# Splitting every step of layer 1, the first level of the part sums by DMA, and another tail, in a DLRM tower

### What does this kernel compute?

```python
def cin(e, filters):          # e: (512, 32 fields, 32), gathered from 32 tables by ids
    prev, outs = e, []
    for W in filters:         # (32*32 -> 128), then (32*128 -> 128)
        z = einsum('bhd,bmd->bhmd', e, prev).reshape(b, h * m, d)
        prev = relu(einsum('bpd,pn->bnd', z, W[0]))
        outs.append(prev)
    return sum(concatenate(outs, axis=1), axis=-1)        # (512, 256)

h = concatenate([cin(e, (filter_0, filter_1)), dense_ctx], axis=1)     # (512, 272)
h = maximum(h @ W_top1 + b_top1, 0)                                    # 512 wide
h = maximum(h @ W_top2 + b_top2, 0)                                    # 256 wide
y = h @ W_top3
```

### What does the change do?

All four full steps of layer 1 are split into high and low and go through PE as three split products; before, two of them did and two were plain fp32. ACT makes two more high copies and POOL two more low differences in each chunk. DVE writes the half step in slot 4 instead of 8 and step 3 in slot 8; the turn of a later chunk's fields is up to three slots earlier. The first level of the part sums is no POOL instruction any more: POOL issues two accumulating DMAs per pair of tiles, which add the upper half of a tile's parts to its lower half within SBUF, and then does the two smaller levels. The addition of the two halves of a chunk's sums moves from ACT and DVE to POOL, and the rectification from DVE to ACT.

In the tail, the last two tiles are summed by one reduction each on DVE, while POOL and ACT sum the earlier tiles. The 16 dense rows of the tower are split in advance into high and low copies stacked on the 128 partitions, so that one pass per output group replaces an fp32 product. The second part of the first dense layer is done for three blocks, and then for the last block.

```diff
-TREE = 3
-LEFTS = 2
+TREE = 2
...
-SPLIT = (1, 2)
-DVE_PAIR = {0: (1,), 4: (2, 3), 8: (0,), 12: (4,)}
+SPLIT = (1, 2, 3, 4)
...
+DVE_PAIR = {0: (1,), 4: (2, 0), 8: (3,), 12: (4,)}
 PAIR_ORDER = [step for steps in DVE_PAIR.values() for step in steps]
-ACT_PAIR_HIGH = {5: 1, 13: 2}
+ACT_PAIR_HIGH = {4: 1, 8: 2, 13: 3, 16: 4}
 ACT_HIGH16, DVE_LOW16 = 9, 12
-PE_PRODUCT = {17: 1, 19: 3, 21: 0, 23: 4, 24: 2}
+PE_PRODUCT = {17: 1, 19: 2, 21: 3, 22: 0, 24: 4}
 PRODUCT_ORDER = list(PE_PRODUCT.values())
...
-ACT_TURN, PE_TURN, ACT_TURNED = 1, 6, 8
-
-ACT_LEFT, DVE_TOTAL, DVE_FOLD = 20, 24, 28
+ACT_TURN, PE_TURN, ACT_TURNED = 0, 4, 5
+
+ACT_TOTAL, DVE_FOLD = 20, 24
...
+        pair_low = [sb(f"pair_low_{i}", [P, COLS], FP32R) for i in range(STEPS - 1)]
+        raw = [sb(f"pair_{i}", [P, COLS]) for i in range(4)]
+        pair = [raw[i % 4][:] for i in range(STEPS - 1)]
         pair_high = {step: sb(f"pair_high_{step}", [P, COLS], FP32R) for step in SPLIT}
-        pair_low = {step: sb(f"pair_low_{step}", [P, COLS], FP32R) for step in SPLIT}
...
+            def add_halves(pair_no, q):
+
+                pool.wait_ge(act_prod, (pair_no + 1) * (2 * EACH))
+                pool.wait_ge(mac, (pair_no + 1) * (2 * MACS))
+                nc.gpsimd.tensor_tensor(mark[:], mark[:], mark[:], ALU.subtract)
+                width = EACH * HG * N2 // 2
+                for ab in range(2):
+                    nc.gpsimd.dma_start(parts[q][ab][:, 0:width], parts[q][ab][:, width:2 * width],
+                                        accum_op=ALU.add).then_inc(added[ab], 16)
+
             def sum_parts(chunk, pair_no, t):
 
                 tile = pair_no * 2 + t % 2
-                src, width, at = parts[t // 2 % 2][t % 2], EACH * HG * N2 // 2, 0
-                if t % 2 == 0:
-                    pool.wait_ge(act_prod, (pair_no + 1) * (2 * EACH))
-                    pool.wait_ge(mac, (pair_no + 1) * (2 * MACS))
-                for level in range(TREE):
-                    if level > 0:
-                        pool.wait_ge(tree, tile * TREE + level)
-                    if level == TREE - 1:
-                        dst = left[t // DC % LEFTS][:, t % DC, :, :].rearrange("p l n -> p (l n)")
-                        if t % DC == 0:
-                            pool.wait_ge(left_free, chunk + 1)
-                    else:
-                        dst = half[:, at:at + width]
-                    nc.gpsimd.tensor_tensor(dst, src[:, 0:width], src[:, width:2 * width],
-                                            ALU.add).then_inc(tree, 1)
-                    src, at, width = dst, at + width, width // 2
+                pool.wait_ge(added[t % 2], (pair_no + 1) * 16)
+                src = parts[t // 2 % 2][t % 2]
+                nc.gpsimd.tensor_tensor(half[t % 2][:], src[:, 0:512], src[:, 512:1024], ALU.add).then_inc(tree, 1)
+                pool.wait_ge(tree, tile * TREE + 1)
+                nc.gpsimd.tensor_tensor(left[:, t % DC, :, :].rearrange("p l n -> p (l n)"),
+                                        half[t % 2][:, 0:256], half[t % 2][:, 256:512], ALU.add).then_inc(tree, 1)
+
+            def sum_left(chunk):
+
+                pool.wait_ge(tree, (chunk + 1) * (DC * TREE))
+                pool.wait_ge(total_rectified, chunk + 1)
+                nc.gpsimd.tensor_tensor(total.rearrange("p (t n) -> p t n", t=DC), left[:, :, 0, :], left[:, :, 1, :],
+                                        ALU.add).then_inc(totalled, 1)
...
             def block_body(k, next_block, one_after):
-                for t in range(tiles if next_block else tiles - 1):
-
-                    if t % DC == DC - 1 and (next_block or t < tiles - DC - 1):
-                        pair_lows(k * CPB + t // DC + 2, (0,))
+                for t in range(0, tiles if next_block else tiles - 2, 2):
                     if t % DC == 0 and (next_block or t < tiles - DC):
-                        pair_lows(k * CPB + t // DC + 1, range(1, len(SPLIT)))
-                    sum_parts(k * CPB + t // DC, k * (tiles // 2) + t // 2, t)
...
+                    add_halves(k * (tiles // 2) + t // 2, t // 2 % 2)
+                    for s in (t, t + 1):
+                        if (next_block and s < rows_at) or (one_after and s > rows_at):
+                            for f in late[s]:
+                                gather(f)
+                    if t % DC == 2 and (next_block or t < tiles - DC - 2):
+                        pair_lows(k * CPB + t // DC + 2, (0, 1))
+                    for s in (t, t + 1):
+                        sum_parts(k * CPB + t // DC, k * (tiles // 2) + t // 2, s)
+                        if s % DC == DC - 1:
+                            sum_left(k * CPB + t // DC)
...
+            pool.wait_ge(tree, (PAIRS - 1) * (2 * TREE))
+            pool.wait_ge(total_rectified, CHUNKS)
+            nc.gpsimd.tensor_tensor(first_totals.rearrange("p (t n) -> p t n", t=2), left[:, 0:2, 0, :],
+                                    left[:, 0:2, 1, :], ALU.add).then_inc(totalled, 1)
+            pool.wait_ge(folded, CHUNKS - 1)
+            pool.wait_ge(z1_step, 2)
+            last_sums = sum2[:, BLOCKS - 1, :, :].rearrange("p t n -> p (t n)")
+            nc.gpsimd.tensor_tensor(two_sums, last_sums[:, 0:2 * N2], last_sums[:, 2 * N2:],
+                                    ALU.add).then_inc(last_tree, 1)
+            pool.wait_ge(total_rectified, CHUNKS + 1)
+            pool.wait_ge(last_tree, 1)
+            nc.gpsimd.tensor_tensor(two_sums, two_sums, first_relu, ALU.add).then_inc(last_tree, 1)
+            pool.wait_ge(last_tree, 2)
+            nc.gpsimd.tensor_tensor(one_sum, two_sums[:, 0:N2], two_sums[:, N2:], ALU.add).then_inc(last_tree, 1)
...
-        def act_left(act, c, u, pairs_before):
-
-            act.wait_ge(tree, (c + 1) * (DC * TREE))
+        def act_total(act, c, pairs_before):
+
+            act.wait_ge(totalled, c + 1)
             act.wait_ge(paired, pairs_before)
-            nc.scalar.copy(x4_bank[:].rearrange("p (t n) -> p t n", t=DC),
-                           left[u][:, :, 0, :]).then_inc(left_copied, 1)
+            nc.scalar.activation(x4_bank[:], total, ACT.Relu).then_inc(total_rectified, 1)
...
-        def dve_total(dve, c, u):
-
-            dve.wait_ge(left_copied, c + 1)
-            half_total = x4_bank[:].rearrange("p (t n) -> p t n", t=DC)
-            nc.vector.tensor_tensor(half_total, half_total, left[u][:, :, 1, :], ALU.add).then_inc(left_free, 1)
-
-        def dve_fold(dve, c, k, total):
-
-            dve.wait_ge(left_free, c + LEFTS + 1)
-            s2 = sum2[:, bass.ds(k, 1), :, :].rearrange("p o t n -> p (o t n)")
-            nc.vector.scalar_tensor_tensor(
-                out=s2, in0=total, scalar=0.0, in1=s2, op0=ALU.max, op1=ALU.add).then_inc(folded, 1)
+        def block_sum(k):
+
+            return sum2[:, bass.ds(k, 1), :, :].rearrange("p o t n -> p (o t n)")
+
+        def dve_fold(dve, c, k):
+
+            dve.wait_ge(total_rectified, c + 2)
+            nc.vector.tensor_tensor(block_sum(k), x4_bank[:], block_sum(k), ALU.add).then_inc(folded, 1)
...
+                                if slot == DVE_LOW16:
+                                    dve_low16(dve, c + 1)
                                 for step in DVE_PAIR.get(slot, ()):
                                     dve_pair(dve, c + 1, 1 - u, step, turn=not last)
-                                if slot == DVE_LOW16:
-                                    dve_low16(dve, c + 1)
...
-            src, width = parts[CPAIRS - 1][1], EACH * HG * N2 // 2
-            for level in range(TREE):
-                if level == 0:
-                    dve.wait_ge(mac, PAIRS * (2 * MACS))
-                else:
-                    dve.wait_ge(last_tree, level)
-                dst = src[:, 0:width]
-                if level == TREE - 1:
-                    dst = left[(CHUNKS - 1) % LEFTS][:, DC - 1, :, :].rearrange("p l n -> p (l n)")
-                nc.vector.tensor_tensor(dst, src[:, 0:width], src[:, width:2 * width], ALU.add).then_inc(last_tree, 1)
-                width //= 2
-            dve.wait_ge(last_tree, TREE)
-            dve.wait_ge(tree, CHUNKS * (DC * TREE) - TREE)
...
+            dve.wait_ge(mac, PAIRS * (2 * MACS))
+            for ab in range(2):
+                nc.vector.tensor_reduce(last_totals[:, ab, :], parts[CPAIRS - 1][ab].rearrange("p (h n) -> p n h", n=N2),
+                                        mybir.AxisListType.X, ALU.add).then_inc(last_total, 1)
+            dve.wait_ge(last_tree, 3)
+            dve.wait_ge(last_total, 1)
+            nc.vector.scalar_tensor_tensor(out=sum_and_third, in0=last_totals[:, 0, :], scalar=0.0, in1=one_sum,
+                                           op0=ALU.max, op1=ALU.add).then_inc(z2_step, 1)
+            dve.wait_ge(last_total, 2)
+            dve.wait_ge(z2_step, 3)
+            nc.vector.scalar_tensor_tensor(out=z2_rows[:, BLOCKS - 1, :], in0=last_totals[:, 1, :], scalar=0.0,
```

(114 more changed lines are left out.)

35 lines of the change are left out of this document (8 added, 27 removed).

### Where does the old version spend its time?

The page is one execution under the profiler, slowest core; times in us unless marked ns, Lnnn a source line. Parts: engine busy times, 40 slices in busy tenths (PEclk is TensorE's granted clock), DMA queues, the critical chain, the costliest instruction groups (busy, mean ns, idle before and its releaser), DMA issues.

```text
span 945.3 us, 17955 instructions
## 1 busy us (share of the span) xinstructions
PE 881.0 (93%) x3551; PEld 650.2 (69%) x3551; DVE 765.0 (81%) x2391; ACT 691.3 (73%) x2347; POOL 773.2 (82%) x582
## 2 busy tenths in 40 slices
PE   0289999999999999999999999999999999999989
PEld 0157777777777777777777777777777777777753
DVE  4068888889888888898888889988888899888893
ACT  2058777787878777878787778787877777877762
POOL 7768899888888999988889989887777877777772
PEclk9999999999999999999999999999999999999999
DMA  6031222222112222221122222211222222102000
GB/s 175 13 105 51 75 75 75 73 72 71 32 50 70 73 74 73 74 71 34 46 69 74 73 74 74 74 38 37 67 71 71 71 71 71 47 29 66 1 1 0
DMA packets 41436, 58.13 MB, mean 61 GB/s; under 512 B 7265, under 2 KB 16033, under 8 KB 41410
## 3 DMA queue, kind: packets, MB, share of 16 engines
q1 hardware_dynamic: 37314, 55.76, 18.6%
q0 software_dynamic: 4096, 2.11, 1.4%
HBM read 54.79 MB, written 3.05 MB: 61 GB/s over the span
## 4 chain that ended last, share of the span: by engine, by line
PE 53%; DVE 26%; issue 14%; POOL 4%; DVEq 2%; DMA 0%; ACT 0%
PE bank L836 38%; DVE acc L721 18%; PE bank L774 12%; POOL rows L331 4%; DVE pair L587 4%; DVE cur_low L598 2%; DVE parts L721 1%; DVEq L718 1%; PE bank L879 1%; DVEq L240 0%; PE bank L866 0%; PE bank L867 0%; DVE sum L629 0%; PE bank L874 0%; DVEq L707 0%
## 5 line engine op out<-in xcount | busy, mean ns | idle before, releaser
L521 ACT ACTIVATE parts<-bank,x 128x128 f32<-128x128 f32 x2048 | 584.8, 385 | 143.5 <-PE bank L836 140.1
L721 DVE SCALAR_TENSOR_TENSOR acc<-bank,x,acc 128x128 f32<-128x128 f32 x1792 | 485.6, 343 | 97.2 <-PE bank L836 96.0
L836 PE MATMUL bank<-w_high,cur_high 128*128 128x512 f32 x1024 | 440.5, 430 | 10.9 <-DVE acc L721 10.0
L836 PE MATMUL bank<-w_low,cur_high 128*128 128x512 f32 x1024 | 401.4, 392 | 0.0
L836 PE MATMUL bank<-w_high,cur_low 128*128 128x512 f32 x992 | 389.1, 392 | 0.0
L352 POOL TENSOR_TENSOR half<-parts 128x1024 f32<-128x1024 f32 x127 | 307.1, 2418 | 92.4 <-DVE parts L721 91.9
L836 PEld LDWEIGHTS bank<-w_high,cur_high 128*128 128x128 f32 x1024 | 192.5, 188 | 105.9 <-DVE acc L721 29.3
L836 PEld LDWEIGHTS bank<-w_low,cur_high 128*128 128x128 f32 x1024 | 193.0, 188 | 48.8 <-issue 14.8
L836 PEld LDWEIGHTS bank<-w_high,cur_low 128*128 128x128 f32 x992 | 186.4, 188 | 41.8
L352 POOL TENSOR_TENSOR half<-half 128x512 f32<-128x512 f32 x127 | 165.5, 1303 | 10.0
L378 POOL DMA_INDIRECT rows_next<-table_dram,ids_next x96 | 92.5, 963 | 17.5 <-issue 7.0
(11 more groups left out here) (77 smaller groups left out, 485.8 us busy)
## 6 DMA issues: line engine op xcount, KB each, us to landing
shifts<-x_scratch SPq DMA_DIRECT2D x155, 256.0 KB
x<-x_scratch SPq DMA_DIRECT2D x31, 256.0 KB, 2.9
x_scratch<-turned SPq DMA_DIRECT2D x31, 64.0 KB, 1.5
rows_next<-table_dram,ids_next POOLq DMA_INDIRECT x96
wt<-w_top_dram SPq DMA_DIRECT2D x2, 512.0 KB, 8.9
x_scratch<-turned SPq DMA_DIRECT2D x31, 32.0 KB, 1.8
rows<-table_dram,ids_sb POOLq DMA_INDIRECT x32, 2.4
w_sb<-w_ab_dram SPq DMA_DIRECT2D x1, 256.0 KB
```

Source lines behind the costliest of these rows:

```text
L521: ins = nc.scalar.activation(parts[q][ab][:, at:at + N2], act_bank[ab][:, i * N2:(i + 1) * N2], ACT.Copy, scale=x0[u][:, h, 2 * q + ab:2 * ...
L721: nc.vector.scalar_tensor_tensor(out=dst, in0=dve_bank[e % 2 * 2 + ab][:, i * N2:(i + 1) * N2], scalar=x0[u][:, h, 2 * q + ab:2 * q + ab + ...
L836: return nc.tensor.matmul(dst[:], cur_half[u][:, cols], w1_half[:, fields], **flags)
```

### What were the times without the change?

| what | value |
|---|---|
| time, median of 3 | 951.88 us (946.05 to 952.69) |
| time of the profiled execution | 947.22 us |
| its span | 945.3 us, 17955 instructions |
| PE busy | 881.0 us, 93% |
| DVE busy | 765.0 us, 81% |
| POOL busy | 773.2 us, 82% |
| ACT busy | 691.3 us, 73% |
| mean traffic | 61 GB/s |

### Did it help?

Run time went down by 4.2%.

The changed kernel took 908.89 us (908.48 to 909.86), the kernel before on the same chip 948.96 (945.13 to 952.69): a ratio of 0.958, interval 0.953 to 0.963. Of the four executions of the kernel before two lie at 945 to 946 us and two at 952; in the later sets its median was 946.6 to 947.4, by which the gain is 38 us. The profiled execution has a span of 906.7 us, against 945.3. The forecast was 935 from 952, so the gain is more than double of what was forecast.

The account below looks back on a forecast made before the run. The prediction took DVE to limit a chunk's first half and PE the second. Gains of 10 us (split steps), 4 (wait before the first product) and 4 (tail) made 18 off 952; it forecast 935 us, 8 times in 10 between 918 and 962.

Parts of the forecast that it names:

- The first half of a chunk: First half of a chunk, DVE busy for all of 11.74 us: same five steps written as before, so nothing expected back.
- The wait before the first product of layer 1: PE, each chunk: with the half step earlier, most of the 0.19 us may go; up to 6 us, 4 counted.
- Two split steps for two plain ones: PE, second half of a chunk: 0.70 us a step instead of 0.86, 0.32 us a chunk, 10 us in 31 chunks.
- The tail, 4 us: Kernel's end, DVE's last sums and PE's dense products: expected to end about 4 us sooner.
- three things that I counted on: Tail: one reduction per tile, split dense rows, most of the last product done ahead; together about 4 us.
- The DMA as the price: Accumulating DMA, open price: 1 MB in and out per pair, beside loads taking 39% of the DMA engines in the second half.
- The rival that I priced at 980 us: Parts freed late, ACT waits about 1.5 us a chunk, PE behind it: 47 us lost against 18; slower by over 1%: 0.20.

### Why was the prediction wrong?

The direction was right, the size was not: 935 us were forecast and 908.89 measured, 40 us off the kernel before instead of 17.

**The main cause** is the order of work on DVE and ACT. With nothing but that order, put into the kernel before (the fold, that is DVE's addition of a finished chunk's sums to those of its block, in slot 24 of the chunk's 32 instead of 28; the half step of layer 1's products in slot 4 instead of 8; the turn, that is the transposition of a later chunk's fields, in slots 0, 4 and 5 instead of 1, 6 and 8; one high copy of ACT in slot 4 instead of 5), the time fell from 946.6 to 918.1 us, ratio 0.969, while the whole change has 0.958. The mean period of a chunk went from 26.97 to 26.05 us, and the whole change brings it to 25.84.

- *The first half of a chunk, in which DVE is busy throughout, gives nothing back, since DVE writes the same five steps of layer 1 there.* This step failed, and most of the miss is here. I counted layer 1's work alone. The fold, 0.60 us on DVE, stood in slot 28, and DVE executes that behind its last wait of the chunk, at the head of the stretch in which it never idles and PE waits for it. In slot 24 it lies in idle time. That one constant in the kernel before took 16 us out of the 31 periods, 0.53 us a chunk, and gave 933.7 us, ratio 0.985; put back into the changed kernel it cost 13 us.
- *The wait before the first product of layer 1, 0.19 us a chunk, of which I counted 4 us in all.* Right mechanism, size off. The matmuls' starts show 0.42 us: the idle time that the profile prints leaves out what a matmul that had to wait takes until the next ones are at their pace again. The half step put back alone took the changed kernel from 908.9 to 918.4 us, 0.32 us a chunk, 10 us. The move does not stand by itself: in the kernel before, with the fold early, the half step in slot 4 made the period 27.23 us, since DVE waited 1.39 us for ACT to copy the turned fields out of the same bank; with the earlier turn the period was 26.47, and with ACT's copy of step 1 ahead of it 26.05.
- *Two split steps for two plain ones, 0.32 us a chunk, 10 us.* Right for a chunk that runs undisturbed, too much in the sum. With the two steps plain again the changed kernel took 912.2 us, period 25.96 against 25.84: 0.12 us a chunk, 4 us. The split makes PE depend on two more differences by POOL a chunk, and in two chunks POOL came late: these lasted 30.3 and 27.2 us instead of about 25.6, which took 6 of the 10 us back. Without these two, the first and the last, the periods are 25.62 and 25.90, 0.28 us apart.
- *The tail, 4 us.* Measured 2.5: from the end of the last layer 2 product to the end of the span 26.3 us before and 23.8 after. Of the three things that I counted on, one gave it: the last product of the first dense layer, mostly done ahead, took 1.3 us instead of 3.4 until the next layer's first product started. DVE's path from its last sums to the transposition behind them took 8.3 us before and after: the two reductions, 7.26 us, replace wide additions of 3.97 us and the smaller additions behind these. The dense rows, 0.80 us each on PE instead of 1.12, were done before that path ended and did not bind. The last chunk, which I had not counted, gave 3.2 us more.
- *The DMA as the price.* It was next to none: an addition landed 5.7 us after its issue, and ACT waited only 0.8 us for parts in 400. The rival that I priced at 980 us (the parts come free late, so that ACT waits 1.5 us a chunk and PE behind it) did not come true. A time like it, 983.4 us, came only when POOL made the additions itself, and there PE waited more for POOL's low differences (45.7 us in 600) than ACT for parts (27.5).

The gains of single parts do not add up exactly (the fold is worth 0.53 us a chunk in one kernel and 0.41 in the other), and why they differ was not tried. What the split, the DMA additions and the sums on POOL bring together on top of the order is 26.05 - 25.84 = 0.21 us a chunk, 6 us, after the two late chunks are paid for, and the last chunk and the tail with it.

### What carries over to other kernels?

Where an engine is full for half of a period and idle in the other, list all of its work in the full half, the bookkeeping of the previous round too, and ask what can be done in the idle half; that needs no faster instruction. Read a stall of matmuls from the distance between their starts, not from the idle time printed beside one. A move that brings a step forward pays only with everything that it waits for, on every engine: try the moves as one set, and follow the wait that remains to the next.

### What did the runs show of the hardware?

- An accumulating DMA within SBUF cost the DMA engines more time per byte than this kernel's loads. The software queue moved 66 MB more than before (68.17 against 2.11) and took 38.8% more of the 16 engines' time in 906.7 us, so 188 GB/s at full load by estimate, while the hardware queue moved 55.96 MB in 19.7%, 313 GB/s. Both are worked out from the pages' queue lines; how much of it is the addition, and how much that both ends lie in SBUF, was not tried.
- POOL's two stops of 3.44 and 1.92 us without a releaser came at the same two places in the runs with the fold or the half step put back (3.27 and 1.91, 3.37 and 1.93). The first is where POOL's loop over the blocks jumps back to its start. There the kernel before has an idle time of 2.36 us too, which its profile puts down to PE, and in both kernels three 8 KB loads of instructions fall within 7 us around it. Around the second, no such load falls. Neither cause was tried. What the stops cost hangs on what PE needs from POOL: with steps 3 and 4 plain, idle times of 3.44 and 1.92 us at these places left the chunks at 26.0 and 25.9 us, as long as the others.
- In the last chunk DVE's additions from SBUF and POOL's slow one another. The addition of 1024 columns took 3.37 us before, beside POOL's work, and 1.22 after:

```profile
900.23 3.37 DVE L696 TENSOR_TENSOR w_sb<-sum 128x1024 f32<-128x1024 f32 x1
```

```profile
867.38 1.22 DVE L740 TENSOR_TENSOR w_sb<-sum 128x1024 f32<-128x1024 f32 x1
```

In the second case it was POOL's addition of 512 columns, begun just before, that took 2.41 us instead of its usual 1.30. The Trainium skill, "SBUF — State Buffer", section "Who interferes with whom", says that a DVE instruction with two inputs in SBUF contends with a GpSimd instruction that reads SBUF; these rows agree. DVE's products in the chunks have one input in PSUM, and took 0.68 us before and after.
